# Macaron block: six stages of routed sequences become five that cross the two FFNs, and the second products of keys and queries go to 16-bit parts

## The edit

The 30 routings are taken as one list and cut into stages of 4, 6, 7, 7 and 6. The third holds sequences 10 to 15 of the first FFN and sequence 0 of the second. By the same formula the units are 20, 28, 32, 32 and 28, 140 in all. The second products of keys and queries, until now fp32 matmuls of `act32` and `at2`, become three 16-bit products each (high x high, high x low, low x high): the Gelu is written twice by ACT, once as 16 bits and once as 32, and DVE subtracts the first from the second (`act_lo`). The weights of these products are kept as 16-bit high and low parts. Two weights of `Plan`'s schedule follow.

```diff
-CHUNKS = ((4, 6, 6), (5, 5, 4))
+CHUNKS = (4, 6, 7, 7, 6)
-NC = max(len(chunks) for chunks in CHUNKS)
+NC = 3
...
-    out, tile = [], 0
-    for ffn in range(2):
-        left = [r for r in SPARSE if r // SEQS == ffn]
...
-            region = SLOT + TOK * max(chunks[i] for chunks in CHUNKS if i < len(chunks))
-            out.append(dict(routings=left[:n], region=region, buffer=i, big=big, tile=tile, tiles=tiles))
+    out, tile, left = [], 0, SPARSE
+    for q, n in enumerate(CHUNKS):
+        big = n * TOK * TOPK // BIG - E
+        small = (n * TOK * TOPK - big * BIG + E * (SLOT - 1)) // SLOT
+        tiles = big + 2 * QUADS
+        region = SLOT + TOK * max(CHUNKS[q % NC::NC])
+        out.append(dict(routings=left[:n], region=region, buffer=q % NC, big=big, tile=tile, tiles=tiles))
+        left, tile = left[n:], tile + tiles
...
-    PE: second=3.47      ACT: gelu=2.0
+    PE: second=2.65      ACT: gelu=3.0      DVE: act_lo=1.21
...
-            piece("second", (n, i), ("gelu", (n, i)), *[("kv", n - 1)] * was, *[("second", (n, 0))] * i)
+            piece("act_lo", (n, i), ("gelu", (n, i)))
+            piece("second", (n, i), ("act_lo", (n, i)), *[("kv", n - 1)] * was, *[("second", (n, 0))] * i)
...
-        at2 = sb("at2", [P, 2, KT, D])
+        at2_hi = sb("at2_hi", [P, 2, KT, D], F16)
+        at2_lo = sb("at2_lo", [P, 2, KT, D], F16)
...
+        def hi_of(i):
+            return flat(kqx[:, 1, 2 * i:2 * i + 2]).bitcast(F16).rearrange("p (h c) -> p h c", h=2)
+        def lo_of(i, h):
+            return act32[:, i, h].bitcast(F16)[:, 0:TOK]
...
             def second_(key):
                 pe.wait_ge(gelu_done, 6 * n + 2 * i + 2)
+                pe.wait_ge(act_lo_done, 4 * n + 2 * i + 2)
...
-                    for k in range(KT):
-                        last = pe.matmul(dst, act32[:, i, k, t * P:(t + 1) * P], at2[:, (K2, Q2)[i], k],
-                                         start=(k == 0), stop=(k == KT - 1))
+                    c, a = slice(t * P, (t + 1) * P), (K2, Q2)[i]
+                    last = three(dst, [(hi_of(i)[:, k, c], lo_of(i, k)[:, c], at2_hi[:, a, k], at2_lo[:, a, k]) for k in range(KT)])
...
             def gelu(key):
+                    if i < 2:
+                        act.activation(hi_of(i)[:, h], side("proj", key, h)[:], ACT.Gelu, scale=INV_W, bias=bias_col[:, i, h:h + 1])
                     act.activation(act32[:, i, h], side("proj", key, h)[:], ACT.Gelu, scale=INV_W,
                                    bias=bias_col[:, i, h:h + 1]).then_inc(gelu_done, 1)
...
+            def act_lo(key):
+                n, i = key
+                for h in range(2):
+                    dve.wait_ge(gelu_done, 6 * n + 2 * i + h + 1)
+                    dve.tensor_tensor(lo_of(i, h), act32[:, i, h], hi_of(i)[:, h], ALU.subtract).then_inc(act_lo_done, 1)
...
             def gather(key):
-                if c == stage[q]["routings"][0] and t == 0:
+                if t == 0 and all(nth("gather", (c, 0)) <= nth("gather", (r, 0)) for r in stage[q]["routings"]):
```

More of the change, by code:

```diff
@@ L69, in stages @@
 def stages():
-    out, tile = [], 0
-    for ffn in range(2):
-        left = [r for r in SPARSE if r // SEQS == ffn]
[L74 to L79, removed]
-            region = SLOT + TOK * max(chunks[i] for chunks in CHUNKS if i < len(chunks))
-            out.append(dict(routings=left[:n], region=region, buffer=i, big=big, tile=tile, tiles=tiles))
-            left, tile = left[n:], tile + tiles
+    out, tile, left = [], 0, SPARSE
+    assert len(left) == sum(CHUNKS)
+    for q, n in enumerate(CHUNKS):
+        big = n * TOK * TOPK // BIG - E
+        small = (n * TOK * TOPK - big * BIG + E * (SLOT - 1)) // SLOT
+        assert big >= 0 and big % 2 == 0 and small <= 4 * QUADS
+        tiles = big + 2 * QUADS
+        region = SLOT + TOK * max(CHUNKS[q % NC::NC])
+        out.append(dict(routings=left[:n], region=region, buffer=q % NC, big=big, tile=tile, tiles=tiles))
+        left, tile = left[n:], tile + tiles
     return out
@@ L139 @@
         PE=dict(turn_w=0.45, small=0.4, turnR=0.90, logits=0.62, rank=0.15, turn_tab=0.23, gate=1.31, up=1.31, down=0.87, dense_down=0.87,
-                turnA=1.04, proj=2.60, second=3.47, gproj=1.31, kv=1.79, z=0.45, apply=1.79, regroup=0.88, out=3.91),
+                turnA=1.04, proj=2.60, second=2.65, gproj=1.31, kv=1.79, z=0.45, apply=1.79, regroup=0.88, out=3.91),
         ACT=dict(small_hi=0.6, w_hi=0.50, w_copy=0.50, norm=1.98, normA=1.98, xs_hi=0.95, xtf_hi=0.91, xtf_lo=0.91, sigmoid=0.30,
-                 silu=0.50, yev=0.50, xta_hi=1.10, gelu=2.0, absolute=0.95, exp=1.95, ln=1.95, gate_gelu=1.9, ot=1.56),
+                 silu=0.50, yev=0.50, xta_hi=1.10, gelu=3.0, absolute=0.95, exp=1.95, ln=1.95, gate_gelu=1.9, ot=1.56),
         POOL=dict(rootR=1.7, rootA=1.7, scatter=5.1, gather=5.1),
@@ L146 @@
                  statsA=1.85, xta_lo=1.21, add_bias=1.21, gate_bias=0.61, finish=1.25,
-                 dense_weights=1.6, dense_sum=0.79, kv_mask=0.34, mix=3.03, gate_out=1.34, residual=1.32))
+                 dense_weights=1.6, act_lo=1.21, dense_sum=0.79, kv_mask=0.34, mix=3.03, gate_out=1.34, residual=1.32))
     MOVES = dict(wload=0.8, load=1.6, store=1.6, zero_rows=5.5, xload=3.4, ystore=0.85, scatter=1.87, gather=1.87)
@@ L159 @@
              "experts", "rank", "slots", "weights")
-    MIDDLE = ("gather", "combine", "statsA", "normA", "turnA", "xta_hi", "xta_lo", "proj", "gelu", "second", "add_bias",
+    MIDDLE = ("gather", "combine", "statsA", "normA", "turnA", "xta_hi", "xta_lo", "proj", "gelu", "act_lo", "second", "add_bias",
               "absolute", "exp", "ln", "finish", "kv", "kv_mask", "z", "mix", "apply", "gate_out", "regroup", "ot", "out",
@@ L206, in __init__ @@
         self.groups, self.n_ffn = weight_groups()
-        self.split, self.n_weights = [kind in ("gu", "at") for kind, _ in self.groups], len(self.groups)
+        self.split, self.n_weights = [kind in ("gu", "at", "at2") for kind, _ in self.groups], len(self.groups)
         self.lay_out()
@@ L774, in macaron @@
         gelu_done = sem("gelu_done")
+        act_lo_done = sem("act_lo_done")
         gproj_done = sem("gproj_done")
@@ L840, in resident @@
             if kind == "at2":
-                return [at2[:, i].rearrange("p k o -> p (k o)")]
+                return [t[:, i].rearrange("p k o -> p (k o)") for t in (at2_hi, at2_lo)]
             return [pw[:].rearrange("p j o -> p (j o)")]
@@ L1235, in second_ @@
                 pe.wait_ge(gelu_done, 6 * n + 2 * i + 2)
-                if n == 0:
-                    pe.wait_ge(w_copied, nth("w_copy", len(groups) - 3 + i) + 1)
+                pe.wait_ge(act_lo_done, 4 * n + 2 * i + 2)
                 for t in range(TT):
@@ L1895, in _ @@
                            count_big=count_big, pick_big=pick_big, count_rest=count_rest, table_cols=table_cols, table=table, prod=prod, shared_sum=shared_sum, combine=combine,
-                           add_bias=add_bias, gate_bias=gate_bias, finish=finish_kq, kv_mask=kv_mask, mix=mix,
+                           act_lo=act_lo, add_bias=add_bias, gate_bias=gate_bias, finish=finish_kq, kv_mask=kv_mask, mix=mix,
                            gate_out=gate_out, residual=residual))
```

## The program it belongs to

```python
x = x + 0.5 * ffn(layernorm(x))
x = x + attn(layernorm(x))
x = x + 0.5 * ffn(layernorm(x))

# ffn: 16 experts of inner size 128, 4 for each token (2 of 4 groups first), and a shared one
scores = sigmoid(x @ router.T); sc = scores + e_bias        # the 4 best of the 2 best groups
h = silu(x @ gate_w[e].T) * (x @ up_w[e].T)
routed = sum over the 4 of weight * (h @ down_w[e].T)
out = routed + silu(x @ sh_gate.T) * (x @ sh_up.T) @ sh_down.T

# attn: 16 heads of 16, per sequence
q = softplus(gelu(x @ q_w1.T + q_b1) @ q_w2.T + q_b2)       # k in the same way: the "second" products
v = gelu(x @ v_w.T + v_b); g = gelu(x @ g_w.T + g_b)
z = 1 / (einsum(q, k.sum(-1)) * SCALE + 256)
out = (q, k, v contracted per head * SCALE + v) * z * g @ p_w.T + p_b
```

## Where the time went without the edit

| | |
|---|---|
| time, median of 3 runs | 1732.29 us (1731.59 to 1733.59) |
| the profiled execution | 1731.78 us, span 1729.8 us |
| PE busy | 1617.3 us, 93% |
| DVE busy | 1098.5 us, 64% |
| POOL busy | 1047.0 us, 61% |
| ACT busy | 931.8 us, 54% |
| PE busy between 865 and 1210 us | 336.37 of 345 us |
| PE busy between 1600 and 1730 us | 112.4 of 130 us |
| calls of `gather` after 1600 us | 102 |
| DMA engines' busy share, 1470 to 1600 us | 1.00 |
| granted PE clock, mean | 0.984 |

### Profiler output for the unedited kernel

One profiled execution on the slowest core, in us unless ns is written; L12 is line 12 of the kernel. 1 busy time (PEld: TensorE's weight loads), 2 busy tenths in 40 slices (PEclk: granted clock), 3 DMA queues, 4 the chain that ended last, 5 costly groups with the idle time before them and its releaser, 6 DMA issues.

```text
span 1729.8 us, 39942 instructions
## 1 busy us (share of the span) xinstructions
PE 1617.3 (93%) x12429; PEld 1246.0 (72%) x12429; DVE 1098.5 (64%) x3414; ACT 931.8 (54%) x1408; POOL 1047.0 (61%) x1187
## 2 busy tenths in 40 slices
PE   5768989999999999999999999999999999999997
PEld 4546667776777777777877777777787787877554
DVE  5885575664864566666645746756555676554877
ACT  5434344435575765775666765766756756422110
POOL 3777776577764367747345553655474677554774
PEclk9889999999999999999999999999999999999999
DMA  6947989997866579757678676678567799999453
GB/s 210 338 149 197 259 236 251 247 275 206 216 186 157 149 173 244 190 150 208 142 170 197 156 186 165 170 172 200 151 182 200 179 260 222 242 244 241 145 161 116
DMA packets 502900, 343.39 MB, mean 199 GB/s; under 512 B 333593, under 2 KB 471985, under 8 KB 502705
## 3 DMA queue, kind: packets, MB, share of 16 engines
q1 hardware_dynamic: 456436, 214.92, 50.3%
q0 software_dynamic: 46080, 125.89, 26.0%
q10 hardware_dynamic: 188, 0.03, 0.0%
HBM read 96.37 MB, written 168.82 MB: 153 GB/s over the span
## 4 chain that ended last, share of the span: by engine, by line
PE 54%; POOL 15%; DVE 14%; issue 8%; ACT 3%; DMA 3%; SPq 2%; DVEq 0%; POOLq 0%; ACTq 0%
PE bank L1190 11%; POOL yg L1544 9%; PE bank L1033 7%; PE bank L1035 7%; PE bank L1034 7%; POOL xd L1530 5%; PE bank L1243 5%; PE bank L1194 3%; DVE xb L1823 2%; PE bank L1137 2%; PE bank L1138 2%; PE bank L1140 2%; PE bank L1304 2%; DVE h L1784 2%; DMA yg<-yd,idx 2%
## 5 line engine op out<-in xcount | busy, mean ns | idle before, releaser
L1530 POOL DMA_INDIRECT xd<-xs,idx x480 | 484.6, 1010 | 369.6 <-DVE idx L1681 154.6
L1544 POOL DMA_INDIRECT yg<-yd,idx x480 | 476.6, 993 | 193.0 <-issue 140.7
L1033 PE MATMUL bank<-xtp,gu 128*128 128x128 f16 (+1 forms) x1728 | 366.1, 238 | 10.3 <-DMA xtp<-xd 5.0
L1034 PE MATMUL bank<-xtp,gu 128*128 128x128 f16 (+1 forms) x1728 | 366.0, 238 | 0.0
L1035 PE MATMUL bank<-xtp,gu 128*128 128x128 f16 (+1 forms) x1728 | 365.4, 237 | 0.0
L1190 PE MATMUL bank<-dn,h 128*128 x1152 | 306.9, 390 | 10.4 <-DVE h L1784 5.4
L1784 DVE SCALAR_TENSOR_TENSOR h<-bank,h 128x512 f32<-128x512 f32 x240 | 165.6, 690 | 231.5 <-PE bank L1035 160.8
L1398 ACT ACTIVATE ybuf<-bank 128x512 f32<-128x512 f32 x288 | 171.3, 595 | 261.7 <-PE bank L1190 255.9
L1391 ACT ACTIVATE h<-bank 128x512 f32<-128x512 f32 x240 | 142.7, 597 | 301.1 <-PE bank L1140 169.7
L1190 PEld LDWEIGHTS bank<-dn,h 128*128 128x128 f32 x1152 | 204.5, 192 | 53.4 <-issue 24.0
L1823 DVE SCALAR_TENSOR_TENSOR xb<-yg,comb,xb 128x256 f32<-128x256 f32 x480 | 195.3, 479 | 54.3 <-DMA yg<-yd,idx 53.8
(11 more groups left out here) (252 smaller groups left out, 2850.7 us busy)
## 6 DMA issues: line engine op xcount, KB each, us to landing
yd<-ybuf SPq DMA_DIRECT2D x144, 256.0 KB
yd<-ybuf SPq DMA_DIRECT2D x288, 128.0 KB
xr<-xb SPq DMA_DIRECT2D x30, 512.0 KB
xb<-xr SPq DMA_DIRECT2D x30, 512.0 KB, 4.5
xb<-in_attn_x_dram SPq DMA_DIRECT2D x16, 512.0 KB, 5.6
out_dram<-xb SPq DMA_DIRECT2D x16, 512.0 KB
xd<-xs,idx POOLq DMA_INDIRECT x480
yg<-yd,idx POOLq DMA_INDIRECT x480
```

The source lines that it names most:

```text
L1033: pe.matmul(out_ap, a_hi, b_hi, start=(i == 0), stop=False)
L1034: pe.matmul(out_ap, a_hi, b_lo, start=False, stop=False)
L1530: pool.indirect_dma_start(out=xd[buffer_of[q]][:, :], out_offset=bass.IndirectOffsetOnAxis(ap=idx[:, r % SEQS, t, k:k + 1], axis=0), in_=x ...
L1544: pool.indirect_dma_start(out=yg[:, half, t % 2, j].bitcast(U32), out_offset=None, in_=yd[buffer_of[q]][:, :], in_offset=bass.IndirectOffs ...
```

## Expected

The prediction took TensorE to bound the kernel where the change acts, with gathers setting the pace only after about 1600 us. It summed 1732 - 45 + 3 + 5 = 1695 us, range 1677 to 1718 us.

## On the chip

Slower: a run takes 2.2% more time than it did.

| | before | after |
|---|---|---|
| time, median | 1732.46 us (4 runs beside it) | 1771.99 us (4 runs) |
| ratio | | 1.0223 (1.0204 to 1.0242): slower |
| span of the profiled execution | 1729.8 us | 1771.5 us |
| PE busy, idle in the span | 1617.3, 112.5 us | 1591.9, 179.6 us |
| idle, 0 to 690 us | 74.3 us | 81.4 us |

A forecast was written before the change was run, and what follows sets the result against it.

The forecast's parts named there:

- What TensorE no longer has to do: On TensorE: 27 us less for 32 second products, 18 us less for four fewer units; together 45 us.
- That this comes off the time since TensorE is the bound: TensorE, busy 336.4 of 345 us between 865 and 1210 us, sets the pace; 45 us less work shortens the kernel.
- The 3 us set aside for the longer wait and the banks: Second products wait longer for input and projections' banks are held longer; 3 us of the saving taken back.
- the tail is about as long: At the end, 96 gathers (120 us) plus 17 us of sums and stores, against 102 gathers after 1600 us before.
- with 5 us added: Ahead of the tail, eight more units must be fed there while the DMA engines are full; 5 us added.
- The strongest way to the other side: Dense units spent early, last tiles late, 96 gathers nearly bare: some 50 us more, 1745 us; chance of slower 0.08.

## Looking back

### Why the prediction was wrong

The main cause: the new cut leaves six sequences in the last stage instead of four, and the last routing, which that stage has to wait for, comes no earlier. From the last scatter to the end the kernel before took 331 us and the changed one 375 us. The two other kernels that ended on four sequences took 307 and 335 us there, the three others that ended on six took 365, 370 and 394 us, with other orders and with either form of the second products (the two with gathers left out are not counted here; they lie at 363 and 374 us). In the median times, the new stages alone, with fp32 second products, cost 3.59%, and with the 16-bit products added 2.23%. With six stages and 144 units as before, but a last stage of six behind two of four, the kernel was 3.45% slower (interval 2.9 to 4.0%, about 60 us); some 23 us of that is a last scatter that comes later, and this cut has a gap of its own ahead of its last stage, so it is no clean price of the last stage. The forecast was 1695 us, faster; measured were 1772 us.

**What TensorE no longer has to do: right.** The forecast had 2.62 us for a second product in 16-bit parts instead of 3.48; the trace has 24 matmuls in 2.61 us (1231.76 to 1234.37), 109 ns each. The Trainium skill, "TensorE: Matmul & The Clock Gate", section "Wait — 56ns, not 53.3ns?", gives the distance from start to start at full clock as the number of columns divided by 2.4 GHz and about 2.5 ns more. Worked out from that, an estimate for 256 columns is 109.2 ns; the trace agrees, with its 109 ns. Four units fewer at 4.4 us each are 18 us more, 45 in all, an estimate that no run took apart.

**That this comes off the time since TensorE is the bound: wrong.** This is the first step that failed. A busy share of 97% in the middle was read as a limit. But the order on each engine is fixed, and the work taken off TensorE did not come off the time. With the 16-bit products alone and every engine in the order of before, the time rose by 0.33% where 27 us, 1.6%, should have come off: by the median 6 us were added, so 33 us came back from elsewhere. In the trace TensorE's idle time grew from 112.5 to 140.3 us, and its busy time fell by 9 us only (the traced execution was 9 us over the median, so a part of both is its own). The added Gelus (44 us on ACT, 690 ns each) and subtractions (43 us on DVE) sit in those two engines' queues ahead of the pair units' own pieces, and the idle time before the down products rose from 10.4 to 24.7 us; that this is the way the time was lost is a reading of the trace. The 3 us set aside for the longer wait and the banks was mis-sized by about 30.

**That the order stays as good: never asked, and wrong.** The list schedule took the new weights and laid another order. The 16-bit products alone in that order cost 1.06%; in the old order 0.33%: about 13 us are the order. In the changed kernel, other priorities for the same pieces gave 1.0074 instead of 1.0223, about 26 of the 39 us lost. So a large part of the loss hangs on the order, and not on the work; even the better one stays slower than before.

**The end: "the tail is about as long", with 5 us added: wrong, and it is the larger miss.** The forecast took 102 gathers behind 1600 us for the kernel before and held them against 96 behind the last tile; it found them alike. The trace of before has 85 behind 1600 us. Behind the last tile there are 88 before and 100 after; 12 more at 1.25 us are 15 us, and the stretch from the last tile to the end went from 134 to 150 us. The larger part lies ahead of that. The last routing comes when the attention of the fourteenth sequence is done, and its last scatter was issued at 1398.5 us before and 1396.5 after, so the work taken off TensorE did not bring it forward. Behind it stood the last stage's 20 units and now stand 28. As five units of the stage before were also still to be evicted in the old kernel and one is in the new, it is 25 units against 29. From the last scatter to the last tile it took 197 us before and takes 225: with the 16 us of the tail, 44 us. In the other kernels with six sequences at the end that stretch is 225 us (twice) and 249, in those with four 171 and 202. The strongest way to the other side that the forecast named, late last tiles and gathers behind them, is what happened in part (1745 us was its time). With the last 32 gathers left out the changed kernel fell by 11 us only, as the dense units' down products run until 1750 us whatever those gathers do. With 32 gathers left out of the stretch before the last tile, it came no sooner behind the last scatter, so those were not at fault; the DMA engines were still busy to 0.93 there, and whether they limit that stretch stays open.

**The middle, which the forecast did not look at.** A stage of seven waits for seven sequences' attention before its first unit can run. In the changed kernel no eviction of a pair unit starts between 977.02 and 1025.10 us, where the third stage is done and the fourth has not scattered its last sequence; with the new stages alone the gap is from 961.12 to 1072.49 us, and in the kernel before, 5 us. Between 970 and 1070 us TensorE was busy 98.23 us before, 84.73 after and 69.87 with the new stages alone; with the last stage enlarged but no crossing stage it was 96.71. That 140 units with crossing stages and 144 without them took nearly the same time (ratios 1.0359 and 1.0345) doesn't price this gap, as the second has another gap, of 94 us, later on.

**The clock.** Behind a pause of 5.43 us the granted clock was 0.50 for 5 us. Its mean over the span fell from 0.984 to 0.966. In the traces TensorE was busy at half clock for 45.6 us before and for 81.8 us after. If what ran there took twice its time, half of it was lost to the clock, 22.8 and 40.9 us: an estimate of 18 us more, which is about the 20 us by which the fall of busy time (25 us) came short of the 45 us. The kernel with six stages and a last one of six has the same 12429 matmul records as the kernel before, and its TensorE is busy 1640.7 us instead of 1617.3; by the same estimate 16 of these 23 us are the clock. "TensorE: Matmul & The Clock Gate" in the Trainium skill, section "What's actually happening", has a clock gate with two levels, 1.2 and 2.4 GHz; the records of these traces, 0.50 and 1.00, agree. In the two pauses read here the low clock stood at and behind the pause; that it is their consequence is a reading, and no run took the clock apart.

How a late gather becomes a pause of TensorE: DVE stood 6.37 us before a sum whose rows had not landed, while a product for TensorE waited behind it. The Trainium skill's "PSUM — Partial Sum Buffer", section "Engine vs sequencer instructions", says that VectorE's queue is strictly first in, first out; the trace agrees.

What stays open: how the loss splits between the larger last stage, the gap in the middle and the order was read from traces, not tried one by one. Whether any order makes the five stages faster than the six was not settled by one other order, and the old stages were not given another order in their turn.

### What to carry to other kernels

A change to a kernel whose engines walk a computed order is two changes, the work and the order; run the new work in the old order first. A busy share near 100% says that an engine is fed; that its work is the limit has to be shown besides: ask which event at the end of the chain (here the last routing) would come earlier, and how much work is left behind it. Cutting a pipeline into fewer, larger stages saves units, but each stage starts only when more sequences are ready, and more work stands behind the last of them. Count events behind the last tile, not behind a round time.

### What the runs showed of the hardware

- Three 16-bit matmuls of 256 columns in place of an fp32 one took 326 ns against 431 ns from start to start (24 of them 2.61 us after, from 1231.76 to 1234.37; the 16 records of eight fp32 ones 3.45 us before, from 1217.61 to 1221.06). The ratio is 0.76.
- A pause of TensorE of 5.4 us was followed by 5 us at half clock; one of 4.2 us (at 1043.9 us, in the kernel after) by a stretch of 5 us at a mean granted clock of 0.64. There a pause cost more than its length.
- In the tails of both kernels, once the last tiles were stored, POOL issued 15 or 16 gathers in 20 us, one each 1.25 us, whether the DMA engines' busy share was 0.45 or 0.69.
